# A graph network of four layers on one core: a branch hint for each engine's loop

## The chip, the cores and the metric

The kernel runs on one core of a Trainium2 chip. The metric is the device time of one execution in microseconds (us). Before the change the median of three runs is 4509.9 us (4505.91 to 4514.98).

## What is computed

`x` holds 32 graphs of 512 nodes with 256 features; all graphs share one adjacency matrix. Four layers follow each other, each with a residual and a layer norm:

```python
    x = _layernorm(x + _L0_gnn_ref(x, adj, ...), axis=-1)
    x = _layernorm(x + _L1_gnn_ref(x, adj, adj[None], ...), axis=-1)
    x = _layernorm(x + _L2_gnn_ref(x, adj, ...), axis=-1)
    x = _layernorm(x + _L3_gnn_ref(x, adj, ...), axis=-1)
```

Layer 0 has two dense layers with one attention behind each; layers 1 to 3 are attentions with 8, 4 and 4 heads. Every attention is of one kind: a score for each pair of nodes, `leaky_relu(f1[i] + f2[j])`, a mask (not in the first of them), a softmax over `j`, and a product with the node values. The code numbers the five attentions 0 to 4.

## The kernel before, in words

One graph is one round of work, 32 rounds in all. The program doesn't finish one graph before it starts the next: an iteration holds steps of up to four graphs. The table `SCHEDULE` writes out by hand, for each of the five engines (SyncE, TensorE, VectorE, ScalarE, GpSimd), the steps of one iteration in the order in which that engine issues them; the number of `~` ahead of a step says how many graphs behind the iteration's number it works. Engines run on their own and wait for each other by semaphores only; there is no barrier in the loop or at its end.

`whole_iteration` emits this list for an engine. Iterations 0 to 3 are written out, so that steps with no graph yet can be left out. Iterations 4 to 31 are one hardware loop, `engine.Fori(LAGS + 1, ROUNDS)` in line 457, whose body stands once in the program and is run 28 times: each engine has its own counter, its own add and its own compare-and-branch at the body's end. 27 of the 28 branches are taken. Iterations 32 to 34 are written out again. Iteration 3 has all steps of an iteration, and it is followed by the loop's first pass with no branch that is taken.

The steps on both sides of the loop's end, and their lines, are:

- VectorE ends with `score.3` (`steep`, line 708) and `rows.3.0` (`mx`, a maximum over rows that ScalarE copied, line 680). It begins with `rows.3.1` (`dg`, line 683), then `score.3.1`, `score.3.2`, `products.3` (line 830), `rest1.3` (line 837) and `T.3.0` (`tm`, line 844).
- TensorE ends with `h.1.0` and `h.1.1` (line 1122). It begins with `score.3` (line 1166), which multiplies by the `dg` that VectorE has just made, then `h.1.2`, `h.1.3`, `rows.1` (line 1159), and then the head products `heads.3.0.0` and on (line 1203), for which `rest1.3` and `T.3.0` must be done.
- ScalarE ends with `rows.3` (line 1008). It begins with the copies `h.1.0` and `h.1.1`, `exps.3`, `h.1.2`, `h.1.3`, and `step.3.0` (`tm`, line 1056), which reads the rows `f1` that SyncE loads.
- SyncE ends with `fw.3` (line 537), which writes rows to memory. It begins with `f1.3.0` (line 545), which loads them again, broadcast over the partitions.
- GpSimd ends with `rstd.4` (line 590) and begins with `load_x` (line 571).

Layers 3 and 4 share the tile names, so `mx` and `dg` of 8 rows occur twice in an iteration, once at the loop's end.

Of the kernel before, what the change touches and what calls it, by code (L numbers as in the profile page):

```python
# [143 lines left out]
def build_program(nc, x_in, adj, mlp1_w, mlp1_b, mlp2_w, mlp2_b, W_fc, a_fc, W_hand, a_hand,  # L144
# [6 lines left out]
    ROUNDS = B  # L151
# [4 lines left out]
    LAGS = max(behind for behind, *_ in steps)  # L156
# [37 lines left out]
    with ExitStack() as ctx:  # L194
# [241 lines left out]
        def whole_iteration(engine, name, steps_of, first):  # L436

            mine = [(behind, step, at) for behind, e, step, at in steps if e == name]  # L440

            def run(it):
                now = it
                for n, (behind, step, at) in enumerate(mine):
                    if isinstance(it, int):
                        if not 0 <= it - behind < ROUNDS:
                            continue
                    elif n % STEPS_A_REGISTER == 0:
                        by = n // STEPS_A_REGISTER + 1
                        now = Ahead(engine.snap(it + by), by)  # L450
                    if isinstance(it, int) and it == behind and (step, at) in first:
                        first[step, at]()
                    steps_of(it)[step]((now, behind), *at)

            for it in range(LAGS + 1):
                run(it)
            with engine.Fori(LAGS + 1, ROUNDS) as it:
                run(it)
            for it in range(ROUNDS, ROUNDS + LAGS):
                run(it)  # L460
# [30 lines left out]
        def _(sp):  # L491
# [34 lines left out]
            def steps_of(it):  # L526
# [21 lines left out]
                return {"fw": fw, "f1": f1}  # L548

            whole_iteration(sp, "sync", steps_of, {})  # L550
            sp.wait_ge(y_stored.sem, 16 * ROUNDS)

        @block.gpsimd
        def _(gp):
# [11 lines left out]
            def steps_of(it):  # L566
# [32 lines left out]
                def pT_sum(r, k):  # L599
# [4 lines left out]
                    if k:  # L604
# [5 lines left out]
                        "load_x": load_x, "load_res": load_res, "store_y": store_y}  # L610

            whole_iteration(gp, "gpsimd", steps_of, {})

        @block.vector
        def _(dve):
# [59 lines left out]
            def steps_of(it):  # L675
# [228 lines left out]
                def residual3(r, l, q, part):  # L904
# [6 lines left out]
                    else:  # L911
# [10 lines left out]
                        "residual2": residual2, "mask": mask, "rest1": rest1, "residual3": residual3}  # L922

            whole_iteration(dve, "vector", steps_of, {
                ("wide_weights", (0, 0)): masks, ("den", ()): score_weights1, ("divide", (0,)): lambda: score_weights(2),
                ("divide", (1,)): lambda: score_weights(3), ("divide", (2,)): lambda: score_weights(4)})
# [359 lines left out]
```

## Time and profile before

| | |
|---|---|
| median of 3 runs | 4509.9 us |
| the profiled execution | 4507.61 us, its span 4506.0 us |
| TensorE matmul busy | 4033.0 us (90% of the span) |
| VectorE busy | 3726.4 us (83%) |
| ScalarE busy | 2593.2 us (58%) |
| GpSimd busy | 1002.5 us (22%) |
| mean granted TensorE clock | 0.95 of full speed |

The span is the time from the first to the last instruction in the profile. Busy time counts the engines' own instructions; branches, register operations and waits belong to an engine's sequencer and are not in it. In the rows below, a name with a q (DVEq, PEldq) is such a sequencer; PEld is TensorE's weight load, whose sequencer also issues the matmuls. "issue" is time in which an engine waited for nothing that the profile shows.

### The profile page before, as it was taken

Reading aid. Unit: us, or ns where it says so; the run is one execution under the profiler, and the core shown is the slowest. Engines: PE = TensorE matmul, PEld = TensorE weight load, DVE = VectorE, ACT = ScalarE, POOL = GpSimd, SP = SyncE. Lnnn points to the kernel's source line nnn. Section 1 sums busy time; section 2 is a strip of 40 time slices with the busy share of each in tenths; the row PEclk is TensorE's granted clock in tenths of the full one; section 3 lists DMA queues with packets and bytes.
Section 4 is the critical chain, followed back from the end, with each engine's and each line's share of the span. In section 5 each row is a group of like instructions: output and inputs, shape, how many; then the busy total and the mean of one; then the engine's idle time right before and its main releaser. Section 6 shows DMA issues by size and latency. Waiting matters only on the chain.

```text
span 4506.0 us, 125858 instructions
## 1 busy us (share of the span) xinstructions
PE 4033.0 (90%) x48676; PEld 3126.9 (69%) x48676; DVE 3726.4 (83%) x7308; ACT 2593.2 (58%) x4935; POOL 1002.5 (22%) x716
## 2 busy tenths in 40 slices
PE   6899998999999999999999999999999998999974
PEld 4677766777767677767677667777667777676763
DVE  5689888888888888888888888888888888888986
ACT  2566655656555656555665555665556565556552
POOL 0122212222212222212222112222122222122221
PEclk8999999999999999999999999999999999999987
DMA  2111111111111111111111111111111111111110
GB/s 73 43 42 49 58 40 46 58 42 49 53 44 47 54 41 54 50 42 51 49 42 58 43 43 58 46 45 56 42 47 58 41 49 53 44 47 53 40 48 29
DMA packets 108343, 217.11 MB, mean 48 GB/s; under 512 B 17824, under 2 KB 19616, under 8 KB 107744
## 3 DMA queue, kind: packets, MB, share of 16 engines
q1 hardware_dynamic: 93120, 158.25, 11.1%
q0 software_dynamic: 13824, 50.34, 3.3%
q8 instruction: 441, 7.23, 0.6%
q14 instruction: 158, 1.29, 0.1%
q10 hardware_dynamic: 800, 0.00, 0.0%
HBM read 190.58 MB, written 17.96 MB: 46 GB/s over the span
## 4 chain that ended last, share of the span: by engine, by line
PE 56%; DVE 20%; issue 12%; ACT 7%; DMA 4%; DVEq 1%; ACTq 0%; POOL 0%; SPq 0%; POOLq 0%
PE bank L1122 31%; PE bank L1203 16%; DVE tm L844 5%; ACT tm L1056 3%; PE bank L1114 3%; PE bank L1248 3%; DVE nm L850 2%; DMA f_rows<-f_dram 2%; DVE regionB L830 2%; PE bank L1231 2%; DVE zbA L741 2%; DVE regionC L837 2%; DVE regionA L732 1%; DVE qB L876 1%; ACT rows L1008 1%
## 5 line engine op out<-in xcount | busy, mean ns | idle before, releaser
L1056 ACT ACTIVATE tm<-f_rows,steep 128x512 bf16<-128x512 f32 x2048 | 1287.7, 709 | 84.7 <-PE bank L1203 47.7
L1203 PE MATMUL bank<-regionC,tm 128*128 128x65 bf16 x12288 | 493.1, 203 | 178.1 <-DVE regionC L837 152.7
L596 POOL TENSOR_TENSOR regionC<-regionC 128x520 bf16<-128x520 f32 x256 | 390.2, 1543 | 956.2 <-DVE regionC L837 956.2
L1203 PEld LDWEIGHTS bank<-regionC,tm 128*128 128x128 bf16 x12288 | 462.1, 104 | 193.3 <-issue 189.0
L590 POOL TENSOR_TENSOR rstd<-ve,minus_half 128x4 f32<-128x4 f32 x128 | 142.5, 1113 | 2006.3 <-DVE ve L809 2006.3
L1203 PE MATMUL bank<-regionC,nm 128*128 128x65 bf16 x12288 | 464.9, 197 | 45.9 <-DVE nm L850 45.7
L1203 PEld LDWEIGHTS bank<-regionC,nm 128*128 128x128 bf16 x12288 | 429.6, 99 | 57.4 <-issue 30.6
L1122 PE MATMUL bank<-wx,regionA 128*128 128x256 f32 (+1 forms) x2048 | 462.5, 381 | 2.1 <-DVE wx L632 2.1
L1122 PE MATMUL bank<-regionA 128*128 128x512 f32 x1024 | 461.8, 599 | 0.0
L1203 PEld LDWEIGHTS bank<-regionB,tm 128*128 128x128 bf16 x12288 | 400.9, 97 | 58.6 <-issue 49.3
L844 DVE TENSOR_TENSOR tm<-tm,maskT 128x2048 bf16<-128x2048 bf16 x256 | 360.6, 1409 | 83.0 <-ACT tm L1056 81.9
L1203 PE MATMUL bank<-regionB,tm 128*128 128x66 bf16 x12288 | 412.1, 193 | 12.4 <-DVE tm L844 12.4
L1122 PEld LDWEIGHTS bank<-wx,regionA 128*128 128x128 f32 x2048 | 382.5, 189 | 57.6 <-DVE wx L632 2.9
L844 DVE TENSOR_TENSOR tm<-tm,priorT 128x2048 bf16<-128x2048 bf16 x256 | 352.1, 1376 | 3.3 <-ACT tm L1056 3.3
L1042 ACT ACTIVATE vhC<-hpC 128x512 f32<-128x512 f32 x128 | 79.7, 623 | 456.1 <-DVE hpC L896 456.1
L1122 PEld LDWEIGHTS bank<-regionA 128*128 128x128 f32 x1024 | 190.5, 191 | 217.1 <-issue 217.1
L850 DVE TENSOR_TENSOR nm<-maskT,tm 128x2048 bf16<-128x2048 bf16 x256 | 314.0, 1227 | 1.0
L596 POOL TENSOR_TENSOR regionB<-regionB 128x528 bf16<-128x528 f32 x128 | 236.8, 1869 | 206.2 <-DVE regionB L837 206.2
L1122 PE MATMUL bank<-wx,xTC 128*128 128x264 f32 x1024 | 250.4, 398 | 15.9 <-ACT xTC L958 15.9
L1122 PE MATMUL bank<-hB,regionB 128*128 128x259 f32 x1024 | 239.0, 385 | 3.2 <-DVE regionB L737 3.2
L680 DVE TENSOR_REDUCE mx<-rows 2x1 f32<-2x512 f32 (+2 forms) x160 | 107.8, 674 | 158.8 <-ACT rows L1008 157.8
L1122 PEld LDWEIGHTS bank<-wx,xTC 128*128 128x128 f32 x1024 | 186.5, 192 | 68.9 <-ACT xTC L958 38.7
(155 smaller groups left out, 7072.8 us busy)
## 6 DMA issues: line engine op xcount, KB each, us to landing
f_rows<-f_dram SPq DMA_DIRECT2D x576, 256.0 KB, 3.2
x_in<-in_x_dram POOLq DMA_DIRECT2D x32, 512.0 KB, 4.3
xB<-in_x_dram POOLq DMA_DIRECT2D x32, 512.0 KB, 4.4
out_dram<-tC POOLq DMA_DIRECT2D x32, 512.0 KB, 3.4
w<-in_L_gnn_mlp_w_dram SPq DMA_DIRECT2D x2, 512.0 KB, 7.3
regionC<-in_adj_dram SPq DMA_DIRECT2D x1, 1024.0 KB, 8.6
wx<-in_L_gnn_W_fc_dram SPq DMA_DIRECT2D x1, 1024.0 KB, 10.8
f_dram<-rows SPq DMA_DIRECT2D x64, 2.0 KB
```

Of the source, the lines that this page charges most:

```text
L590: gp.tensor_tensor(ly.rstd[:, :], ly.ve[:, :], minus_half[:, :], ALU.pow).then_inc(ly.rstd_ready.sem, 1)
L596: gp.tensor_tensor(flat(x2, t), flat(x1, t), upper(x1, t), ALU.subtract).then_inc(L[l].rest2_ready.sem, 1)
L680: ins = dve.tensor_reduce(ly.mx[0:2 * H, :], fr[l], AX.X, ALU.max)
L741: dve.reciprocal(A.rden[:, :], bank(("den",))[:, :]).then_inc(rden_ready.sem, 1)
L830: dve.tensor_tensor(x0[:, two, :, a, 0:F], h, x0[:, two, :, a, F:F + 1].broadcast_to([P, 2, H, F]), ALU.mult).then_inc(ly.product_ready.se ...
L844: dve.tensor_tensor(x, x, mask, ALU.min).then_inc(L[l].T_ready.sem, 1)
L850: dve.tensor_tensor(nm[nm_slot[job]][:, :, :].rearrange("p t n -> p (t n)"), maskT[:, :, :].rearrange("p t n -> p (t n)"), tm[tm_slot["T", ...
L1056: act.activation(tm[tm_slot[job]][:, t, :], f1_rows[f1_slot["f1", l, h]][:, :], ACT.Relu, scale=STEEP, bias=L[l].steep[:, t, h:h + 1]).the ...
L1114: last = pe.transpose(out[:, n * P:(n + 1) * P], src[:, t, k * P:(k + 1) * P], ident[:, :])
L1122: last = pe.matmul(out[:, 0:n], lhsT(k), rhs(k), start=(k == 0), stop=(k == K - 1))
L1203: last = pe.matmul(out[:, t * n:(t + 1) * n], w[:, j, t * P:(t + 1) * P], x, start=(t == 0 and j == 0 and part == 0), stop=(t == NT - 1 an ...
L1248: last = pe.matmul(out[:, n * D:(n + 1) * D], Bs.xT[:, k, t * P:(t + 1) * P], woT[:, k, :], start=(k == 0), stop=(k == KD - 1))
```

## The change

The loop is opened with a call that also asks for a hint; start, end, engine and body are the same.

```diff
             for it in range(LAGS + 1):
                 run(it)
-            with engine.Fori(LAGS + 1, ROUNDS) as it:
+            with nc.Fori(LAGS + 1, ROUNDS, engines=bass.OrderedEngineSet([engine.engine]), hint_back_edge=True) as it:
                 run(it)
             for it in range(ROUNDS, ROUNDS + LAGS):
                 run(it)
```

The hint is an instruction of its own, the first of the loop's body on each engine. It names the branch at the body's end, so that it is executed once in each pass, long before that branch. This is VectorE's program at the top of the loop, as the difference between before and the change (`mx` is the end of iteration 3, the rows after line 457 are the body):

```order
@@ -526,4 +526,5 @@
 L680 TENSOR_REDUCE mx<-rows 8x1
 L457 UNCONDITIONAL_BRANCH
+L457 BRANCH_PREFETCH_HINT
 L457 ISA
 L683 TENSOR_SCALAR dg<-ident,mx 8x4
```

One instruction is added and nothing else has moved. On TensorE, at the same place (`xTA` holds the input of `h.1`, line 1165 is the step `score`):

```order
@@ -193,4 +193,5 @@
 L1122 MATMUL bank<-wx,xTA 128x258 x4
 L457 UNCONDITIONAL_BRANCH
+L457 BRANCH_PREFETCH_HINT
 L457 ISA
 L1165 ISA
```

Here too one instruction is added, ahead of the loop's register operation. ScalarE, GpSimd and SyncE get one each in the same way.

## Rows read from the trace of the kernel before

**Rows 1.** Waits of VectorE: us in total, times, the longest.
```profile
DVE dg L683 <- issue: 66.6, 27, 3.5
```

**Rows 2.** Line 457 over the whole span: duration min/median/max in ns, first and last start.
```profile
L457 DVEq FUSED_REGOPS  x28: 74/74/74, 470.1 to 4153.6; - x28
...
L457 DVEq ALU_OP  x28: 40/40/40, 603.4 to 4286.8; - x28
...
L457 PEldq COMPARE_BRANCH  x28: 83/3633/4805, 602.4 to 4285.8; - x28
...
L457 ACTq COMPARE_BRANCH  x28: 40/45/54, 602.8 to 4286.3; - x28
```

**Rows 3.** Line 457 around one taken branch, 2090 to 2125 us.
```profile
L457 PEldq COMPARE_BRANCH  x1: 3810/3810/3810, 2105.6 to 2105.6; - x1
...
L457 ACTq COMPARE_BRANCH  x1: 45/45/45, 2106.0 to 2106.0; - x1
L457 ACTq FUSED_REGOPS  x1: 59/59/59, 2106.3 to 2106.3; - x1
...
L457 DVEq COMPARE_BRANCH  x1: 63/63/63, 2106.6 to 2106.6; - x1
...
L457 PEldq FUSED_REGOPS  x1: 50/50/50, 2109.4 to 2109.4; - x1
L457 DVEq FUSED_REGOPS  x1: 74/74/74, 2109.6 to 2109.6; - x1
```

**Rows 4.** The chain that ended last, at that branch: start us, us, what.
```profile
2106.70 2.93 issue
```

**Rows 5.** Timeline at that branch, VectorE, then TensorE: start us, us, instruction, idle before.
```profile
2106.55 0.68 DVE L680 TENSOR_REDUCE mx<-rows 8x1 f32<-8x512 f32 x1 [1.16 <-ACT rows L1008]
2109.75 0.22 DVE L683 TENSOR_SCALAR dg<-ident,mx 8x4 f32<-8x4 f32 x1 [2.52 <-issue]
...
2105.68 1.91 PE L1122 MATMUL bank<-wx,xTA 128*128 128x258 f32 x8
2110.03 0.58 PE L1166 MATMUL bank<-dg,ones 8*128 8x4 f32 x2 [2.44 <-DVE dg L683]
2110.54 3.81 PE L1122 MATMUL bank<-wx,xTA 128*128 128x258 f32 x8
...
2119.77 3.68 PE L1203 MATMUL bank<-regionC,tm 128*128 128x65 bf16 x64 [3.93 <-DVE regionC L837]
```

**Rows 6.** Timeline of iteration 3's start, then its end where the loop is entered.
```profile
336.58 0.68 DVE L680 TENSOR_REDUCE mx<-rows 8x1 f32<-8x512 f32 x1 [1.25 <-ACT rows L1008]
...
470.05 0.68 DVE L680 TENSOR_REDUCE mx<-rows 8x1 f32<-8x512 f32 x1 [1.25 <-ACT rows L1008]
470.76 0.22 DVE L683 TENSOR_SCALAR dg<-ident,mx 8x4 f32<-8x4 f32 x1
...
480.21 3.68 PE L1203 MATMUL bank<-regionC,tm 128*128 128x65 bf16 x64 [5.78 <-DVE regionC L837]
```

**Rows 7.** Timeline where the loop is left: the branch is not taken.
```profile
4286.81 0.68 DVE L680 TENSOR_REDUCE mx<-rows 8x1 f32<-8x512 f32 x1 [1.16 <-ACT rows L1008]
...
4297.09 3.68 PE L1203 MATMUL bank<-regionC,tm 128*128 128x65 bf16 x64 [5.76 <-DVE regionC L837]
```

**Rows 8.** The chain that ended last, where the loop is entered: SyncE's loads.
```profile
470.05 1.37 DMA f_dram<-rows
...
472.44 3.51 DMA f_rows<-f_dram
```

**Rows 9.** Stretches from `mx` to the head products: entry, taken branch (PEclk is third from last).
```profile
470.00:480.20 10.20, 3.96 (x19) 2.60 (x19) 7.79 (x13) 7.46 (x17) 2.11 (x3) 0.90 0.30 104
2106.50:2119.80 13.30, 6.45 (x21) 4.01 (x21) 7.45 (x13) 7.08 (x17) 2.15 (x3) 0.62 0.23 83
```

**Rows 10.** DMA queues in one iteration, 2106.4 to 2243.0 us: packets, MB, share.
```profile
q8 instruction: 14, 0.23, 0.7%
q14 instruction: 5, 0.04, 0.1%
```

## The prediction

> **What bounds the kernel now.** I read the waits first. VectorE's small `dg` comes 27 times after idle time that nothing in the profile explains, 66.6 us in all, 3.5 at most [rows 1]. 27 is the number of taken branches, and `dg` is VectorE's first step in the loop's body. So I asked for line 457, where the loop's own instructions stand [rows 2]: on TensorE's sequencer a branch lasts 3633 ns in the median, on ScalarE's 45 ns. The one branch of TensorE that falls through is the minimum, 83 ns.
>
> Next is one such end of an iteration, instruction by instruction [rows 3]. TensorE's branch starts at 2105.6, lasts 3.81 us, and the first instruction of the body follows at 2109.4. VectorE's branch lasts only 63 ns, from 2106.6, but its first instruction comes at 2109.6, about 2.9 us later. ScalarE goes from its branch to its next instruction in 0.3 us. So two engines out of five lose some 3 us each, side by side.
>
> Is it on the path? The chain that ended last runs through it as 2.93 us of "issue" between `mx` and `dg` [rows 4]. The timelines [rows 5] show what hangs on it. `mx` ends at 2107.23, TensorE has finished `h.1.1` at 2107.59, and then both stand still until `dg` (2109.75) and the product that reads it (2110.03). The head products, with which TensorE's long busy stretch begins, start at 2119.77, which is 13.22 us after `mx` started.
>
> The trace also holds the same place without a taken branch. Where the loop is entered, after iteration 3, `dg` follows `mx` at once (470.05 + 0.68, then 470.76), and the head products start 10.16 us after `mx` [rows 6]. Where the loop is left they start 10.28 us after it (4286.81 to 4297.09) [rows 7]. The reader should see that these two are the program's own measurement of what a branch that costs nothing would give.
>
> **The change, part by part.**
>
> *What goes.* If the hint has the body's first block of code at hand when the branch is taken, the stop on TensorE and VectorE shrinks to what ScalarE shows, 0.3 us [rows 3]. From 2106.6 VectorE would then be in the body at about 2107.0 and wait for `mx` (2107.23); TensorE, from 2105.6, at about 2106.0 and wait for its own matmuls (2107.59). So the rest of the branch is hidden on both.
>
> *What is late next.* Not `dg` any more, but the rows that SyncE writes and loads again: where the loop is entered, a write of 1.37 us and a load of 3.51 us are the chain [rows 8]. That is why the head products start 3 us earlier there, and not by all that the engines' stops add up to. The price per branch at this place is 13.22 - 10.16 = 3.06, or 13.22 - 10.28 = 2.94.
>
> *Is it given back later in the iteration?* Lengths of whole iterations answer that. From the first to the last end of the body VectorE needs (4286.8 - 603.4) / 27 = 136.42 us [rows 2]; each of these spans holds one taken branch. Iteration 3 takes 470.05 - 336.58 = 133.47 us [rows 6], the loop's first pass 603.4 - 470.1 = 133.3 us [rows 2], and neither has a taken branch at its start. The mean of the two is 133.4. So a taken branch costs 3.0 us of a whole iteration, as much as at its own place: nothing is given back. I take 3.0, so 27 x 3.0 = 81 us.
>
> *What is added.* One hint per engine and pass. No row shows such an instruction. From below its cost is nothing; a gain beyond the branch is excluded, since it computes nothing. From above the nearest rows are the loop's other sequencer instructions, 74 ns on VectorE [rows 2], so 0.1 us on each engine, 3 us if nothing hid it. It stands where VectorE and TensorE wait for `mx` and for matmuls, as worked out above, so I take nothing. The fetch itself is one block more beside the 14 and 5 that the two instruction queues carry in an iteration, 0.7% and 0.1% of the DMA engines' time [rows 10]: nothing.
>
> *The last branch.* It falls through, against the hint, and now costs 83 ns on TensorE [rows 2]. If the code after the loop is then fetched late, that is one stop of the kind that goes, 3 us, once; if it is at hand, nothing. I take the 3 us.
>
> The sum is -81 + 3 = -78 us. Against the profiled execution, 4507.6 us, it gives 4430; the median of the runs stands 2.3 us above that execution, so **4432 us**.
>
> The Trainium skill gives a price that speaks against this sum: "Advanced Engine Details and Errata", section Control Flow Timing, has some 51 ns for a branch and 108 ns for compare-and-branch. By it the loop's end would be worth 27 x 0.1 = 3 us at most. The trace disagrees on TensorE with its 3633 ns and agrees on ScalarE with 45, so I go by the trace.
>
> **How far this can be off.** What is not fixed is the matmul rate behind the stop. After the wait 8 matmuls of `h.1` take 3.81 us, and just before it 8 of the same shape take 1.91 [rows 5]; the granted clock is 0.62 over the stretch with the branch and 0.90 over the one without [rows 9], so part of it runs at 1.2 GHz and part at 2.4. The first 64 head products take 3.68 us in all three places [rows 5 to 7], so the low clock is left there at about the same point, because the other wait of TensorE (3.93 us, 5.78 without the branch) stays. If the low level ended or lasted 0.7 us of work differently, that is 27 x 0.7 = 19 us. With this the likeliest case spans 4412 to 4452.
>
> **The rivals.**
>
> *The hint does nothing.* The instruction is executed, and the block is fetched when the branch is taken, as now. For it: the profile shows no hinted branch anywhere, and only two engines stop, so it is not shown that a hint reaches what stops them. Against it: the stop begins with the branch and is absent where the branch isn't taken, and there are some 130 us from the hint to the branch for a fetch. Time: 4510, or 4513 with the hint's own 0.1 us unhidden. The page "Runtime: NRT & Kernel Launch" of the Trainium skill, section Instruction fetch mechanics, says that prefetch is purely sequential and that a taken branch to code outside the two pages held must wait for a fetch; by the first half a hint could not help. The trace agrees with the second half on TensorE and VectorE.
>
> *One engine of the two is cured.* If only TensorE is, VectorE's first instruction still comes at 2109.6 and `dg` when it does now: no gain, 4510. If only VectorE is, TensorE's first instruction at 2109.4 bounds the product, which now starts at 2110.03 [rows 3, 5]: 0.6 us less per branch, 27 x 0.6 = 16 us, 4494. A block that comes half in time gives values between that and the forecast.
>
> *Slower: the hinted block takes the place of the next block in order.* One instruction queue moves 14 blocks in an iteration [rows 10], most of them while TensorE's matmuls leave no gap. If keeping the loop's head at hand makes TensorE meet one later block that isn't there, it stops for what a branch costs now, 3.63 us [rows 2], in a stretch where nothing covers it. One such stop per pass already decides: 3.63 - 3.0 = 0.6 us more per pass, 4510 + 16 = 4526. With two it is 4510 + 27 x 4.3 = 4625. For it: only the number of blocks. Against it: blocks in order come without a stop now, although many are fetched per pass.
>
> **How the numbers follow.** The forecast has 0.72; one engine cured, or half in time, 0.09; no effect 0.11; slower 0.08. The predicted time is that of the first, 4432. The range takes all of it, 4412 to 4452, and reaches on through the partial cures to 4500, which leaves out 2 in 10: no effect and slower, and a little of the partial cases. A measurement of this kernel tells about 0.2%, 9 us, from no change. Faster by more: 0.72 and 0.05 of the partial cases, 0.77. Within 0.2%: no effect and 0.04, 0.15. Slower: 0.08.
>
> **What the profile after would show.** If right: TensorE's branch of some 0.1 us in the median where it was 3.6; VectorE's wait of `dg` on "issue" gone from the list; the first body instruction within 0.5 us of the branch on both; head products 10.2 us after `mx`; the body's ends 133.4 us apart; the chain at this place through SyncE's write and load. If the branches are short and the iteration is still over 135 us, another wait has taken the stop's place, and the prediction is wrong in its step "given back later". If TensorE's branch is still 3.6 us, the hint does nothing. If branches are short and TensorE shows new idle time with cause "issue" in the middle of an iteration, it is the slower rival.

## The result, and the profile after

The change takes 4486.57 us (median of 4 runs, 4480.92 to 4492.17) beside 4511.95 us for the kernel before (4 runs): a ratio of 0.9945, with an interval of 0.9928 to 0.9963. It is faster by 0.55%, and equal times lie outside the interval, but the gain is 25 us where the forecast was 78. The time lies in the range, and beside it lies one of the rivals: only VectorE cured, 4494 us.

The page of the change begins so (span; then two DMA queues: packets, MB, share). Before, the span was 4506.0 us.

```profile
span 4486.3 us, 125998 instructions
...
q8 instruction: 439, 7.19, 0.6%
...
q14 instruction: 23, 0.19, 0.0%
```

Line 457 over the whole span, as in [rows 2] (duration min/median/max in ns, first and last start):

```profile
L457 DVEq BRANCH_PREFETCH_HINT  x28: 39/39/61, 471.0 to 4133.5; - x28
...
L457 DVEq ALU_OP  x28: 40/40/40, 604.0 to 4268.1; - x28
...
L457 PEldq BRANCH_PREFETCH_HINT  x28: 36/40/45, 469.9 to 4135.7; - x28
...
L457 PEldq COMPARE_BRANCH  x28: 87/3486/3906, 603.0 to 4267.1; - x28
```

Both hints are executed 28 times. TensorE's branch still takes 3486 ns in the median, where it took 3633 [rows 2]; a kernel without TensorE's hint will show 3446, so that difference isn't the hint's. One iteration now takes (4268.1 - 604.0) / 27 = 135.71 us instead of 136.42, so 0.71 us less, and 27 x 0.71 = 19 us is nearly the whole difference of the spans of the two profiled executions (4506.0 - 4486.3 = 19.7).

The same line around one taken branch, as in [rows 3]:

```profile
L457 PEldq COMPARE_BRANCH  x1: 3487/3487/3487, 2093.6 to 2093.6; - x1
...
L457 DVEq COMPARE_BRANCH  x1: 61/61/61, 2094.7 to 2094.7; - x1
...
L457 DVEq FUSED_REGOPS  x1: 74/74/74, 2095.0 to 2095.0; - x1
```

VectorE is in the body 0.3 us after its branch; it was 2.9 to 3.0 us. TensorE gets there at 2093.6 + 3.49 = 2097.1. The timeline of VectorE, then TensorE, at this branch, as in [rows 5]:

```profile
2094.61 0.68 DVE L680 TENSOR_REDUCE mx<-rows 8x1 f32<-8x512 f32 x1 [1.16 <-ACT rows L1008]
2095.32 0.22 DVE L683 TENSOR_SCALAR dg<-ident,mx 8x4 f32<-8x4 f32 x1
...
2097.54 0.38 PE L1166 MATMUL bank<-dg,ones 8*128 8x4 f32 x2 [1.90 <-issue]
2097.85 2.01 PE L1122 MATMUL bank<-wx,xTA 128*128 128x258 f32 x8
...
2106.56 3.63 PE L1203 MATMUL bank<-regionC,tm 128*128 128x65 bf16 x64 [5.63 <-DVE regionC L837]
```

`dg` follows `mx` at once. But its reader on TensorE starts 2.93 us after `mx` started, and 3.48 before [rows 5]: only 0.55 us of the stop is gone. The head products start 11.95 us after `mx` here and 13.22 before [rows 5], but the branch of [rows 5] is a late one: averaged over the 27 taken branches of each trace they start 12.08 us after `mx` in the change and 12.74 before, 0.66 less. The chain of waits has the rest under the same name as before, "issue", now ahead of TensorE's product instead of VectorE's `dg` [rows 4]:

```profile
2095.64 1.90 issue
```

The list of waits shows the exchange for the whole span. VectorE's 66.6 us before `dg` [rows 1] are off the list, and a new line of 27 waits stands there (us in total, times, the longest):

```profile
PE bank L1166 <- issue: 51.1, 27, 2.3
```

So the hint worked on VectorE and did nothing for TensorE's branch. The experiments ask why, and whether the forecast holds once TensorE's stop is gone too.

### The profile page after: what moved, and what is told of

The parts are those of the page before. It is cut to its first block, busy times and chain, and to the rows that moved or that the text cites. A ratio compares the mean times of both kernels' runs of the same rounds, so it can differ in the third digit from the quotient of the medians.

```text
span 4486.3 us, 125998 instructions
## 1 busy us (share of the span) xinstructions
PE 4020.5 (90%) x48676; PEld 3119.6 (70%) x48676; DVE 3716.9 (83%) x7308; ACT 2598.4 (58%) x4935; POOL 1009.6 (23%) x716
## 3 DMA queue, kind: packets, MB, share of 16 engines
q8 instruction: 439, 7.19, 0.6%
## 4 chain that ended last, share of the span: by engine, by line
PE 61%; DVE 16%; issue 10%; ACT 7%; DMA 5%; DVEq 0%; ACTq 0%; POOL 0%; SPq 0%; POOLq 0%
PE bank L1122 32%; PE bank L1203 19%; ACT tm L1056 4%; DMA f_rows<-f_dram 3%; PE bank L1231 3%; DVE tm L844 3%; PE bank L1248 3%; PE bank L1114 3%; DVE nm L850 3%; DVE regionB L830 2%; DVE regionC L837 2%; DMA f_dram<-rows 1%; ACT rows L1008 1%; DVE mx L680 1%; ACT xTB L958 1%
## 5 line engine op out<-in xcount | busy, mean ns | idle before, releaser
L1203 PEld LDWEIGHTS bank<-regionC,nm 128*128 128x128 bf16 x12288 | 431.5, 100 | 60.5 <-issue 32.9
L844 DVE TENSOR_TENSOR tm<-tm,priorT 128x2048 bf16<-128x2048 bf16 x256 | 339.1, 1325 | 3.7 <-ACT tm L1056 3.7
```

Of the source, the lines that this page charges most:

```text
L844: dve.tensor_tensor(x, x, mask, ALU.min).then_inc(L[l].T_ready.sem, 1)
L1203: last = pe.matmul(out[:, t * n:(t + 1) * n], w[:, j, t * P:(t + 1) * P], x, start=(t == 0 and j == 0 and part == 0), stop=(t == NT - 1 an ...
```

## Experiments

In all of them the loop stands in a helper at the end of the file, so that its line is 1302, 1312 or one near it. Where nothing else is said, a time is of one execution; the kernel before took 4503 to 4510 us (medians) on the chips of these runs.

### Each engine alone

`e1_vector_only` gives the hint to VectorE alone, `e8_tensor_only` to TensorE alone:

```diff
-            with engine.Fori(LAGS + 1, ROUNDS) as it:
-                run(it)
+            rounds_loop(nc, engine, name, run, LAGS + 1, ROUNDS)
...
+HINT_AT = {'vector': 'top'}
...
+        with nc.Fori(first, last, engines=on, hint_back_edge=hinted == "top") as it:
+            run(it)
```

> Only VectorE's loop has the hint; the four others run as before the change. Theory 1 (the whole gain of the change is VectorE's stop; TensorE's hint, at the top of its body, does nothing): span as with the change, 4486 us, plus or minus 6; VectorE's first body instruction 0.4 us after its branch, its idle time ahead of dg gone, TensorE's branch 3.5 us in the median. Rival (TensorE's hint gives part of it): span nearer to 4506, and TensorE's branch back at 3.63 us or more. Rival (the hints on ScalarE, GpSimd and SyncE cost something): span clearly under 4480.

Measured: 4485.8 us, the change's time. Of e1, line 1302 over the whole span:

```profile
L1302 PEldq COMPARE_BRANCH  x28: 83/3446/4765, 603.7 to 4262.7; - x28
```

Of e1, the waits of TensorE:

```profile
PE bank L1166 <- issue: 48.6, 27, 3.2
```

With no hint on TensorE its branch takes 3446 ns, with one 3486. So in the change TensorE's hint doesn't shorten the branch; it isn't half in time.

> Only TensorE's loop has the hint. Theory 1 (no hint acts on TensorE): the time of the kernel before, 4506 us plus or minus 6, VectorE's stop of 2.9 us as before, TensorE's branch 3.5 to 3.7 us. Rival (the hint shortens TensorE's stop a little, as 3.63 against 3.49 us in the medians could mean): branch near 3.45 us and up to 4 us less.

Measured: 4504.55 us, the time before (4506.97 on that chip). TensorE's branch lasts 3463 ns in the median with its hint, 3446 without one in e1. VectorE's wait of [rows 1] is back in the waits of e8:

```profile
DVE dg L683 <- issue: 63.6, 27, 2.6
```

### TensorE without a branch

Here TensorE's iterations 4 to 31 are written out, so that it has no loop. `e7_tensor_unrolled` keeps the other four hints, `e9_unrolled_no_hints` has none; `e12_tensor_unrolled_5` is the kernel of e7, run five times.

```diff
-            for it in range(LAGS + 1):
-                run(it)
-            with engine.Fori(LAGS + 1, ROUNDS) as it:
+            for it in range(LAGS + 1 if name != "tensor" else ROUNDS):
                 run(it)
+            if name != "tensor":
+                rounds_loop(nc, engine, name, run, LAGS + 1, ROUNDS)
```

> TensorE has no loop at all: its 28 passes are written out, the other four engines loop with their hints. Theory 1: with no branch on TensorE the iteration takes 133.4 us, span 4424 to 4434, as with the turned list. Rival (code in order costs TensorE something too, which the loop's passes also pay, or the chain is another): 4470 or more. If it is faster than the turned list by over 10 us, the turned list still pays for its branch.

> The kernel of e7 again, timed: TensorE's passes written out, hints on the four other engines. Theory 1: 4425 to 4435, 1.5 to 2% less than the kernel before and some 1.2% less than the change. If its median is over 4445, the single look of e7 was a lucky one.

Measured: 4429.21 us, and 4432.34 (4429.03 to 4434.89), a ratio to before of 0.9827 (0.9813 to 0.9840). Of e12, VectorE's add at the body's end:

```profile
L1302 DVEq ALU_OP  x28: 40/40/40, 606.4 to 4208.7; - x28
```

(4208.7 - 606.4) / 27 = 133.42 us for an iteration: the 133.4 that the prediction read from iteration 3 and the loop's first pass [rows 2, 6]. With both stops gone, the forecast's price and its time (4432 us) are right.

> TensorE's passes are written out as in e7, and no engine has a hint. So TensorE has no stop, and VectorE has the one of before, 2.8 us from its branch to the body. Theory 1 (the two stops lie side by side, and either one alone holds nearly all of the iteration): span 4485 to 4506, of the 78 us that both cures give at most a quarter. Rival (VectorE's stop alone is covered by VectorE's slack once TensorE doesn't stop): near 4430. The turned list without hints, at 4529, would then have been slow for a reason of its own, the code behind its branch.

Measured: 4514.26 us, within 0.2% of before (4510.27 on that chip). Of e9, the waits of VectorE:

```profile
DVE dg L683 <- issue: 63.9, 27, 2.5
```

Of e9, VectorE's add at the body's end:

```profile
L1302 DVEq ALU_OP  x28: 40/40/40, 608.1 to 4293.0; - x28
```

(4293.0 - 608.1) / 27 = 136.48 us, as before. The four spans are: neither cured 4506, TensorE alone 4513 (e9), VectorE alone 4484 (e1), both 4428 (e7). The two stops lie side by side: TensorE's cure alone gives nothing, VectorE's alone 22 us, and whichever comes second brings most of the 78, at least 56.

### Is TensorE's hint too early, or too late?

Four kernels keep all hints, and move TensorE's from the top of the body to a later step. In the order of their distance to the branch, in the traces: 54 us (`score.0`), 32.9 (`heads.2.6.0`), 18.6 (`wout.0`) and 10.5 (`xT.3`). TensorE's last request for code before the branch, the last packet of its queue q8, comes some 25.5 us ahead of it, so two of the hints stand ahead of that request and two behind it.

```diff
+HINT_AT = {'sync': 'top', 'tensor': ('wout', 0), 'vector': 'top', 'scalar': 'top', 'gpsimd': 'top'}
...
+    with nc.body(f"{name}_rounds", valid_engines=on):
+        run(nc.snap(counter, min_val=first, max_val=last - 1))
+        nc.regs_alu(counter, counter, 1, op=mybir.AluOpType.add)
+        engine.br_lt(counter, last, on_true=f"{name}_rounds", on_false=f"{name}_rounds_end").branch_hint(MARKED[name])
```

> As the two before, with TensorE's hint at the step score.0 in the middle of its body, some 60 to 70 us and about half of the body's blocks ahead of its branch. Theory 1a, if what the hint brings is dropped by the blocks that follow: branch 3.5 us and span 4486, as at the top. Theory 1a, if a hint counts only in the blocks next to the branch or is kept for some blocks: branch under 0.5 us and span 4430. Theory 1b: 4486.

> All five hints, TensorE's at the step heads.2.6.0, some 33 us ahead of its branch and ahead of the request for the body's last block (25.6 us ahead of the branch). Theory A (TensorE doesn't act on a hint): branch 3.4 to 3.5 us, span 4484 plus or minus 6. Rival (TensorE acts, but only on a hint in the last blocks and ahead of that request): branch under 0.5 us, span 4430.

> All five hints, but TensorE's stands at the step wout.0 of its body, some 16 us ahead of its branch, after the body's last block of code has been asked for. Theory 1a (at the top, 135 us and 14 blocks ahead, TensorE's hint is too early: what it brings is gone when the branch comes): TensorE's branch falls from 3.49 us to under 0.5, the head products start 10.2 us after mx, the ends of the body are 133.4 us apart, the span is 4430 us. Theory 1b (TensorE's sequencer doesn't act on the hint at all, wherever it stands): branch 3.5 us, span 4486 us as with the change.

> As the one before, with TensorE's hint at the step xT.3, some 6 us ahead of its branch. Theory 1a: a fetch that takes 3.5 us from the branch fits into 6 us, so branch under 0.5 us and span 4430. Theory 1b: 3.5 us and 4486.

Measured: 4485.82, 4481.24, 4480.34 (median of 6 runs; ratio to before 0.9952, 0.9938 to 0.9966) and 4483.54 us: all of them the change. Line 1312 of e4, with the hint 54 us ahead:

```profile
L1312 PEldq COMPARE_BRANCH  x28: 88/3422/3887, 604.1 to 4263.1; - x28
```

Of e13, 32.9 us ahead:

```profile
L1312 PEldq COMPARE_BRANCH  x28: 88/3574/3867, 603.1 to 4260.1; - x28
```

Of e2, 18.6 us ahead:

```profile
L1312 PEldq COMPARE_BRANCH  x28: 88/3376/3919, 602.4 to 4252.5; - x28
```

Of e3, 10.5 us ahead:

```profile
L1312 PEldq COMPARE_BRANCH  x28: 88/3368/3864, 602.1 to 4262.7; - x28
```

The branches still last 3.4 to 3.6 us in the median. Distance isn't what is wrong with TensorE's hint: the theories that it is forgotten on the way, or comes too late, don't explain these four and the hint at the top.

### The branch at another step

If TensorE's stop can't be cured it can be moved to where TensorE waits anyway. In `e5_rotated_hints` its list begins with the head products and ends with the four steps that stood first; `e6_rotated_no_hints` is the same without any hint.

```diff
-        ~~score.3 ~h.1.2 ~h.1.3 ~rows.1 ~~heads.3.0.0 ~~heads.3.1.0 ~score.1 ~~heads_n.3.0.0 ~~heads.3.2.0
+        ~~heads.3.0.0 ~~heads.3.1.0 ~score.1 ~~heads_n.3.0.0 ~~heads.3.2.0
...
-        ~rows.3 h.1.0 h.1.1""",
+        ~rows.3 h.1.0 h.1.1 ~score.3 h.1.2 h.1.3 rows.1""",
```

> All five hints at the top, and TensorE's list is turned by four steps: score.3, h.1.2, h.1.3 and rows.1 of the next pass now stand at the end of its body, so that its taken branch lies where it waits for the head products' weights anyway, 5.8 us where no branch is taken. Theory 1 (TensorE's branch, 3.5 us, which no hint shortens, is all that is left of the stop): the branch still lasts about 3.5 us, but nothing waits for it; the head products start 10.2 to 10.4 us after mx instead of 12.1; the branches are 133.4 us apart instead of 135.7; 27 x 2.3 = 62 us less than with the change, span 4424 to 4434. Rival (the stop at the branch was not what held the iteration, and 135.5 us are set by another chain): branches stay 135 to 136 us apart, span 4470 to 4490.

Measured: 4458.25 us (median of 4 runs), a ratio of 0.9887 (0.9867 to 0.9907). Of e5, line 1302:

```profile
L1302 PEldq COMPARE_BRANCH  x28: 87/3596/4227, 608.8 to 4239.8; - x28
...
L1302 DVEq ALU_OP  x28: 40/40/40, 604.8 to 4235.6; - x28
```

Of e5, the waits of TensorE:

```profile
PE bank L1203 <- issue: 8.7, 16, 0.8
```

The branch is as long as ever in the median, 3596 ns, but of it the head products wait 8.7 us in all: the rest lies beside their wait for `regionC`. An iteration takes (4235.6 - 604.8) / 27 = 134.48 us, so 1.1 are still missing to 133.4. Part of them is this wait (0.3 per pass). Most of the rest stands 50 to 60 us behind `mx`, where ScalarE's `tm` (line 1056) waits for the rows that SyncE loads: 37.4 us in all, 18.7 in e12, so 0.7 per pass more. No run shows what in the turned list delays them.

The median hides three branches. At 24 of the 27 taken ones the last packet of TensorE's queue came 30 to 31 us ahead, 228 to 268 of TensorE's instruction records before the branch, and they last 3.2 to 4.2 us. At three the queue moved one more packet, 2.0 to 2.1 us and 16 records ahead, and these last 0.46 to 0.49 us. So a hint can act on TensorE. One of the three, in line 1302, and the DMA queues of e5 from 2080 to 2083 us (packets, MB, share):

```profile
L1302 PEldq COMPARE_BRANCH  x1: 461/461/461, 2083.0 to 2083.0; - x1
...
q8 instruction: 1, 0.02, 1.9%
```

> TensorE's list turned as in the run before, and no hint on any engine. VectorE's stop of 2.9 us is back, TensorE's is hidden: this is the case in which only TensorE is cured. Both theories by the rows of before: dg comes when it did (3.2 us after mx started), so little is gained, span 4495 to 4508, the iteration 136 us or more. If it comes near 4430, VectorE's stop was never on the path.

Measured: 4530.24 us, slower than before, and the expectation missed. Of e6, the waits of VectorE:

```profile
DVE dg L683 <- issue: 64.4, 27, 2.6
```

Of e6, VectorE's add at the body's end:

```profile
L1302 DVEq ALU_OP  x28: 40/40/40, 605.4 to 4311.2; - x28
```

(4311.2 - 605.4) / 27 = 137.25 us. That is 0.8 us more than in e9 (136.48), where TensorE doesn't stop either, and e5 takes 1.1 more than e12: the turned list itself costs about a microsecond, with hints and without. The loss doesn't arise at the branch, since the head products start 12.47 us after `mx` (mean of 27), where they started 12.74 before.

Without a hint a late packet doesn't help. At ten of the 27 taken branches TensorE's queue moved a packet 2.1 to 6.7 us (10 to 37 records) ahead, and all 27 last 3.3 to 3.9 us. One of the ten, in line 1302, and the DMA queues of e6 from 2118 to 2120 us:

```profile
L1302 PEldq COMPARE_BRANCH  x1: 3700/3700/3700, 2125.4 to 2125.4; - x1
...
q8 instruction: 1, 0.02, 3.0%
```

### When a hint is too late, and where it fails on other engines

VectorE's loop as written isn't fetched again once its hint acts, so it can't answer this. So its body is made four iterations long (7 passes, 6 taken branches). `e10_vector_long_top` has the hint at the body's top, some 540 us ahead of the branch; `e11_vector_long_late` has it at `quotient.2.1` of the last of the four, 22 us ahead.

```diff
+        if hinted == "top":
+            MARKED[name] = engine.mark_branch_hint_location()
+        for k in range(4):
...
+            run(nc.snap(counter, min_val=first, max_val=last - 1))
+            nc.regs_alu(counter, counter, 1, op=mybir.AluOpType.add)
```

> All five hints, and VectorE's body holds four rounds (7 passes, 6 taken branches), so that it is four times as long; its hint stays at the top. Read from VectorE's branch to its next instruction at the 6 taken branches. Theory A (a hint acts on VectorE whatever the body's length, and not on TensorE, whose sequencer is another): 0.35 us, as with the change. Theory B (a hint only keeps a body that fits from being fetched again; TensorE's body is too long for that): about 2.8 us, as without a hint, and the second instruction queue, 23 packets with the change, back at over 100. The span tells little: 4480 to 4490 in both.

> As e10, with VectorE's hint at the step quotient.2.1 of the pass's last round, some 20 us and 40 instructions ahead of the branch. Theory A: 0.35 us. Theory B: 2.8 us, as a late hint did nothing on TensorE. If the late hint gives 0.35 us and the one at the top 2.8 us, a hint acts near its branch, and TensorE's late hints of e2 and e3 failed because of the engine.

Measured: 4499.26 us for each. Of e10, the branch (line 1320) and the body's first instruction (line 1312, the hint):

```profile
L1320 DVEq COMPARE_BRANCH  x1: 68/68/68, 2100.1 to 2100.1; - x1
...
L1312 DVEq BRANCH_PREFETCH_HINT  x1: 39/39/39, 2100.6 to 2100.6; - x1
```

Of e11, the branch and the first instruction (line 1318):

```profile
L1320 DVEq COMPARE_BRANCH  x1: 68/68/68, 2097.0 to 2097.0; - x1
...
L1318 DVEq FUSED_REGOPS  x1: 74/74/74, 2099.8 to 2099.8; - x1
```

Of e11, the waits of VectorE, now 6, as many as branches taken:

```profile
DVE dg L683 <- issue: 14.5, 6, 2.6
```

0.5 us against 2.8. A hint 540 us ahead acts, one 22 us ahead doesn't. The long body is fetched anew in each pass (q14 moves 118 packets in e10, 23 in the change) and its hint acts all the same, so theory B falls. In both kernels VectorE's instruction queue moves its last packet before the branch 24.7 us ahead of it: in e11 the hint stands behind that request, in e10 ahead of it. So a hint seems to act through a later request for code that the engine makes anyway, and not by one of its own. That is argued from these two places and the three branches of e5; no view shows what a packet holds. (Six cures of VectorE alone are worth some 6 x 0.7 = 4 us by the change, less than single runs tell apart. That both kernels take some 13 us more than the change was not looked into.)

On ScalarE, which doesn't stop in the loop as written, a body of four iterations does. `e14_scalar_long_top` has its hint at the top, `e15_scalar_long_none` has no hint on ScalarE, and `e16_scalar_long_moved` is e14 with the body loaded at another place in the blocks in which code is fetched:

```diff
+    engine.addr_align(256, offset=32, max_nops=0)
     nc.br(f"{name}_rounds", engines=on)
     with nc.body(f"{name}_rounds", valid_engines=on):
```

> All five hints, and ScalarE's body holds four rounds, with its hint at the top. From its branch to its next instruction at the 6 taken branches: 0.3 to 0.6 us if a hint acts on ScalarE as on VectorE; 2.8 us if VectorE is the only engine on which it acts. Span 4480 to 4500.

> As e14 without ScalarE's hint: 2.8 us at the 6 taken branches if a long body is what makes a branch stop, as on VectorE; 0.3 us if ScalarE never stops. Only with 2.8 us here does e14 say anything. Span 4480 to 4510.

> The kernel of e14 (ScalarE's body holds four rounds, hint at its top), with the body's first instruction loaded at slot 32 of a block of code, so that the branch lies some 80 instructions into a block of 128 instead of some 5. Theory C (a hint makes the next request for a block, which is made on entering the block with the branch, bring the target; it helps only as far ahead of the branch as that entry is): from the branch to the next instruction 0.3 to 0.6 us where e14 had 2.4 to 2.6. Theory D (ScalarE doesn't act on a hint): 2.3 to 2.8 us again.

Measured: 4498.49, 4490.83 and 4488.6 us. A branch of e14 and the instruction after it:

```profile
L1320 ACTq COMPARE_BRANCH  x1: 49/49/49, 2099.2 to 2099.2; - x1
...
L1312 ACTq BRANCH_PREFETCH_HINT  x1: 31/31/31, 2101.5 to 2101.5; - x1
```

The same of e16:

```profile
L1321 ACTq COMPARE_BRANCH  x1: 49/49/49, 2096.1 to 2096.1; - x1
...
L1313 ACTq BRANCH_PREFETCH_HINT  x1: 31/31/31, 2096.5 to 2096.5; - x1
```

2.3 to 2.6 us in e14 (2.6 to 2.8 in e15, with no hint), and 0.4 to 0.5 in e16. The same hint at the same distance fails or acts by where the code lies. Some 128 of ScalarE's instruction records lie between two packets of its queue; the last packet is 132 to 134 records ahead of the branch in e14 and 79 in e16, so the branch is in e14 about the fifth instruction from its block, in e16 about the eightieth. The order of the three times doesn't follow from these 6 stops (6 x 2 us is 12 at most, and e15 without a hint is faster than e14), so times prove nothing here; the branches do.

### TensorE's loop at another place in its blocks

Where does TensorE's branch lie? Its queue moves (7.19 MB / 439) 16 KB a packet. In the profile of the change it moves one packet between 2066 and 2070 us and then none until the branch at 2093.6. The DMA queues of the change from 2066 to 2070 us (packets, MB, share):

```profile
q8 instruction: 1, 0.02, 1.5%
```

By the instruction records, TensorE has about 210 instructions left to the branch at that request. Against the helper of the runs above, `e17_tensor_moved` is the change, with the body of TensorE's loop loaded at the start of a block, and `e18_tensor_slot220` the same with the body at slot 220:

```diff
         with nc.Fori(first, last, engines=on, hint_back_edge=hinted == "top",
+                     head_slot={engine.engine: 0} if name == "tensor" else None) as it:
             run(it)
```

> The kernel with the change, with TensorE's body loaded at the start of a block of code, so that its branch lies at another place in its block: about 95 of 256 instructions in, instead of some 210. Theory C for TensorE too (its branch was only badly placed): branch under 0.5 us, span 4430. Theory A (TensorE doesn't act on the hint): branch 3.4 to 3.6 us, span 4484 plus or minus 8.

Measured: 4426.73 us, beside 4506.93 for the kernel before. Line 1302 of e17 (the 29th branch is the jump into the moved body):

```profile
L1302 PEldq COMPARE_BRANCH  x29: 88/357/372, 469.4 to 4205.0; - x29
...
L1302 DVEq ALU_OP  x28: 40/40/40, 603.5 to 4205.9; - x28
```

TensorE's branch takes 0.36 us, and an iteration (4205.9 - 603.5) / 27 = 133.42. The timeline of e17 at the branch is that of the loop's entry [rows 6]:

```profile
2069.02 0.68 DVE L680 TENSOR_REDUCE mx<-rows 8x1 f32<-8x512 f32 x1 [1.16 <-ACT rows L1008]
2069.73 0.22 DVE L683 TENSOR_SCALAR dg<-ident,mx 8x4 f32<-8x4 f32 x1
...
2070.01 0.38 PE L1166 MATMUL bank<-dg,ones 8*128 8x4 f32 x2
...
2079.18 3.68 PE L1203 MATMUL bank<-regionC,tm 128*128 128x65 bf16 x64 [5.78 <-DVE regionC L837]
```

The head products start 10.16 us after `mx`, and the chain of waits runs, at the next branch, through SyncE's write and load, as in [rows 8]:

```profile
2203.37 1.38 DMA f_dram<-rows
2204.76 3.11 DMA f_rows<-f_dram
```

> As e17, with TensorE's body loaded at slot 220 of a block of 256 instructions, so that the branch lies about 60 instructions into its block. If the place of the branch decides (early in a block is good, as long as some 4 us are left for the fetch): branch under 0.5 us, the passes 133.4 us apart, 4425 to 4435. If the place of the body's first instruction decides (only a body that starts at or near a block's start is brought in): branch 3.4 to 3.6 us, 4480 to 4492. A stop between 0.5 and 3 us would say that the fetch comes too late from so close to the branch.

Measured: 4420.34 us (4419.53 to 4423.59, 5 runs), a ratio to before of 0.9815 (0.9802 to 0.9828); the interval of e12 (0.9813 to 0.9840) overlaps it, but this kernel keeps its loop. It has the lowest median of all and beats both kernels of the case. Line 1302 of e18:

```profile
L1302 PEldq COMPARE_BRANCH  x29: 88/452/470, 470.4 to 4199.3; - x29
...
L1302 DVEq ALU_OP  x28: 40/40/40, 604.5 to 4200.3; - x28
```

0.45 us for the branch, 133.18 us for an iteration. In e17 the last packet before the branch at 2068.0 falls between 2055 and 2058 us. The DMA queues of e17 there:

```profile
q8 instruction: 1, 0.02, 2.4%
```

In e18 it falls between 2062 and 2065 us, for the branch at 2068.6. The DMA queues of e18 there:

```profile
q8 instruction: 1, 0.02, 2.2%
```

At these requests TensorE had about 87 instructions left in e17 and 41 in e18, so the branch lay some 90 and 50 into its block; it lay about 210 in where the hint failed. With a hint at the body's top, then, the place of the loop decides whether it acts. No run has the moved loop without its hint. The nearest is e6: no hint, a packet 35 to 37 records ahead of the branch (41 in e18) at five branches, and each lasts 3.4 to 3.7 us. So a packet shortly before the branch cures nothing without a hint; that the moved loops need theirs stays an argument.

These runs don't show which quantity of the place it is: the body's length is fixed, so its first instruction and its branch move together. Where a hint at the top acted, the engine's last packet came 16 (e5), 41 (e18), 78 (e10), 79 (e16) and 87 (e17) records ahead of the branch; where it failed, 132 to 134 (e14), about 210 (the change) and 228 to 268 (e5). No place between was tried, and why 210 fails stays open.

## Why the prediction was right in sign and wrong in size

- **"What goes" is the step that failed.** It let the stop on TensorE *and* VectorE shrink to ScalarE's 0.3 us, on the condition that the hint has the code at hand. The condition held on VectorE (0.3 us from branch to body) and not on TensorE (3486 ns with the hint, 3446 without). The step treated one hint on five engines as one event. What it lacked is that a hint's effect hangs on where each engine's loop lies in its blocks of code. The place itself can be read from the trace of before (at the branch of [rows 3] 217 of TensorE's records follow the last packet of q8); that it matters, no row of before shows.
- **The rival "one engine is cured" came true**, and near its price: 27 x 0.6 = 16 us, from TensorE's first instruction, which bounds the product. The span lost 19.7, the medians differ by 25. Its other half is right too: TensorE alone gives nothing (e9, 136.48 us an iteration).
- **The price of a branch, 3.0 us, was right.** e12 and e17 have 133.42 us an iteration where the sum had 133.4; before it was 136.42. "Nothing is given back" holds, but that the price at the branch's own place is the same 3.0 was luck: the one branch read, 13.22 us, is a late one. Over all 27 the head products start 12.74 us after `mx`, against 10.22 in e12, so 2.5 us are lost there, and the remaining 0.5 comes later in the iteration (VectorE is 2.6 us behind e12 at 30 us after `mx`, and 3.1 at 110 us).
- **"What is late next" was right.** In e17 the head products start 10.16 us after `mx`, and the chain there is SyncE's write and load.
- **"What is added" was right.** The hint takes 31 to 61 ns on the engines shown (below the prediction's bound of 0.1 us), and e17 lands on the sum without it: 4506.0 - 27 x 3.0 = 4425, its span 4425.2.
- **The last branch's 3 us** were not there. From VectorE's last add to the span's end there are 219.2 us before, 218.2 in the change and 219.2 in e17. In e18 there are 221.6, but runs in which the hint fails reach 222.8 (e2), and behind e18's last branch TensorE has no wait on "issue"; e17 has one of 0.6 us there.
- **"The hint does nothing"** came true for TensorE alone. The Trainium skill, "Runtime: NRT & Kernel Launch", section Instruction fetch mechanics, has prefetch purely sequential and makes a taken branch to code outside the pages held wait for a fetch. The second half agrees with every unhinted stop here. The first doesn't hold for a hinted branch: VectorE goes from branch to body in 0.3 us where it took 2.9, at the same place, and e17's branch takes 0.36 us against 3.63 before. The measurement decides.
- **The slower rival** didn't come: no new idle time with cause "issue" stands in the middle of an iteration, only TensorE's old stop under a new name.
- **One reading was loose.** The prediction finds the trace to agree with 51 and 108 ns on ScalarE, with its 45. That a branch without a stop is short agrees; the 45 ns are less than half of the 108.

With 0.09 on the partial cures against 0.72 on the full one, the prediction leaned on a single step, that two engines which stop alike are cured alike. The range held the time, because it reached on through the partial cures.

## What to carry to other kernels

Where engines stop side by side at a loop's end, a cure is worth little until the last of them is cured: look, on each engine apart, at the time from the branch to the body's first instruction, before and after. A branch hint is no promise; if a branch stays at microseconds with it, move the loop's place in its code blocks (here worth a further 55 to 60 us for one jump ahead of the loop) before giving it up. And the same program place without a taken branch, at the loop's entry, told here what a cured branch is worth: 133.4 us an iteration, where the cured kernels took 133.42 and 133.18.

## What was not expected of the hardware

- The instruction queue q14 moved 158 packets before and 23 in the change. Of the page of before (packets, MB, share):

```profile
q14 instruction: 158, 1.29, 0.1%
```

  That is (158 - 23) / 27 = 5.0 fewer per pass, all that it moved in an iteration [rows 10]. In e1, with VectorE's hint alone, it moved 24. So with its hint acting, VectorE's loop is not fetched again, by that count. TensorE's queue, q8, moved 441 and 439.
- TensorE's branch with a hint that acts still takes 0.36 to 0.45 us, while VectorE's takes 0.06 and 0.3 to the next instruction. TensorE's branch record holds its whole stop; on VectorE and ScalarE the stop lies between the branch's record and the next.
- A hint 22 us ahead of the branch did nothing where the engine's last request for code came earlier (e11), though the stop itself is about 3 us.
